# Transformer layer on eight cores: row maxima copied by ScalarE straight into the query rows

## The diff under test

1. The maxima are split into two parts of the fp32r type (`mparts`), not three bf16 parts: 2 small GpSimd operations per unit in place of 4.
2. `turn_max` transposes each group (of two) and each head and half-tile by itself: 8 transposes of 128x2 fp32 per unit in place of 2 of 128x16 bf16.
3. `copy_max` is two ScalarE copies of 2x512 per unit, which write straight into the query rows. `mrows`, `place_max` and their 16 transfers are gone.
4. The blocks' rows move, so that the two maximum rows lie at row 32 of each group of 50 rows. `maxima` now runs over 50 rows too, with zeros in the queries' maximum rows; two transfers (`no_max`) write zeros and ones there for quads 1 to 3, and for quad 0 ScalarE adds the ones as it copies the keys.
5. All 36 `stack` transfers are on SyncE's queue, the low and high parts of a quad in one sequence; GpSimd has none.
6. The four engine orders and the table of PSUM banks are anew; 10 warm-up matmuls instead of 14.

```diff
-KQ = 3 * DH
-KM = KQ + 3
-MR = 16
+MAX_ROWS = 2
+KM = 3 * DH + MAX_ROWS
+BLOCK_AT = (0, DH, 2 * DH + MAX_ROWS)
+MAX_AT = 2 * DH
-WARM = 14
+WARM = 10
...
 PE_ORDER = order("""
-    project-0-0 project-0-1 select-0-0 select-0-1 select-1-0 ... select-3-0 select-3-1 project-1-0 project-1-1
+    project-0-0 project-0-1 project-1-0 select-0-0 project-1-1 select-0-1 select-1-0 ... select-3-0 select-3-1
...
-    project-3-0 project-3-1 maxima-12 maxima-13 turn_max-0 maxima-14 maxima-15 values-2 values-3 values-0 values-1 maxima-16 maxima-17
-    maxima-18 maxima-19 maxima-20 maxima-21 scores-0 maxima-22 maxima-23 scores-1 turn_max-1 products-0 scores-2 maxima-24 maxima-25
+    project-3-0 project-3-1 maxima-12 turn_max-0 maxima-13 values-0 values-1 maxima-14 scores-0 scores-1 values-2 maxima-15 maxima-16
+    scores-2 values-3 maxima-17 maxima-18 scores-3 turn_max-1 maxima-19 maxima-20 maxima-21 products-0 products-1 scores-4 maxima-22
...
 SP_ORDER = order("""
-    ones-1 ones-0 stack-1-0 stack-1-1 load_wo stack-2-0 place_max-0 stack-2-1 place_max-1 place_max-2 load_tokens place_max-3 place_max-4
-    place_max-5 place_max-6 place_max-7 store-0-0 store-0-1 store-1-0 store-1-1
+    no_max stack-1-0 stack-1-1 stack-1-3 stack-1-4 stack-1-2 stack-1-5 stack-2-1 stack-2-2 load_wo stack-2-4 stack-2-0 stack-2-3 stack-2-5
+    load_tokens stack-3-0 stack-3-1 stack-3-4 stack-3-3 stack-3-5 stack-3-2 store-0-0 store-0-1 store-1-0 store-1-1
...
                 elif event[0] == "place_max":
-                    u = event[1]
-                    half, quad = UNIT_ORDER[u]
...
-                    sp.wait_ge(mrow_done, nth(ACT_ORDER, "copy_max", u))
-                    for group in range(GROUPS):
-                        first = ROWS * group + KQ
-                        sp.dma_start(qs[first:first + 3, 2 * quad:2 * quad + 2, TH * half:TH * (half + 1)].bitcast(F32),
-                                     mrows[6 * group:6 * group + 6, u % 2, :].bitcast(F32)).then_inc(mrow_in[u], 16)
...
                 elif event[0] == "split_max":
...
+                    m = negmax[:, u % 2].rearrange("p t (s g) -> p t s g", s=GROUPS)
+                    high, low = (mparts[:, u % 2, :, :, :, n] for n in range(MAX_ROWS))
...
+                    nc.gpsimd.tensor_tensor(high, m, no, ALU.add).then_inc(m_step, 1)
+                    pool.wait_ge(m_step, u + 1)
+                    nc.gpsimd.tensor_tensor(low, m, high.bitcast(F32), ALU.subtract).then_inc(m_split, 1)
...
                 elif event[0] == "copy_max":
-                    copy(mrows[:, u % 2, :], home("turn_max", u).bitcast(BF16)[0:MR, 0:TH]).then_inc(mrow_done, 1)
+                    u, group = event[1:]
+                    half, quad = UNIT_ORDER[u]
+                    first = ROWS * group + MAX_AT
...
+                    copy(qs[first:first + MAX_ROWS, 2 * quad:2 * quad + 2, TH * half:TH * (half + 1)],
+                         home("turn_max", u, group)[0:MAX_ROWS, :].rearrange("p (g n) -> p g n", g=2)).then_inc(mrow_done, 1)
...
                 elif event[0] == "turn_max":
...
-                    for t in range(HT):
-                        last = nc.tensor.transpose(home("turn_max", u).bitcast(BF16)[0:MR, t * P:(t + 1) * P],
-                                                   mparts[:, u % 2, t, :], identb[:, :])
+                    for group in range(GROUPS):
+                        wait_home(pe, "turn_max", u, group)
+                        for g in range(2):
+                            for t in range(HT):
+                                last = nc.tensor.transpose(home("turn_max", u, group)[0:MAX_ROWS, g * TH + t * P:g * TH + (t + 1) * P],
+                                                           mparts[:, u % 2, t, group, g, :].bitcast(F32), ident[:, :])
...
                 elif event[0] == "scores":
...
                     if kt == 0:
-                        if u == 0 or UNIT_ORDER[u - 1][1] == 0 and quad:
-                            pe.wait_ge(ones_in[min(quad, 1)], 16 * GROUPS)
-                        pe.wait_ge(mrow_in[u], 16 * GROUPS)
+                        pe.wait_ge(mrow_done, max(nth(ACT_ORDER, "copy_max", u, b) for b in range(GROUPS)))
```

More of the change, by code:

```diff
@@ L45 @@
 W_SCALE = 1.0 / 127.0
+BLOCK_AT = (0, DH, 2 * DH + MAX_ROWS)
+MAX_AT = 2 * DH
 Q_LOW, K_LOW = 2, 0
 HIGH_BLOCKS, LOW_BLOCKS = (slice(0, 2), slice(1, 3)), (slice(Q_LOW, Q_LOW + 1), slice(K_LOW, K_LOW + 1))
-HIGH_STACKS = [(block, which, group) for block, which in ((0, 0), (1, 0), (1, 1), (2, 1)) for group in range(GROUPS)]
-LOW_STACKS = [(block, which, group) for block, which in ((Q_LOW, 0), (K_LOW, 1)) for group in range(GROUPS)]
+STACKS = ((0, 0), (1, 0), (1, 1), (2, 1), (Q_LOW, 0), (K_LOW, 1))
 UNIT_ORDER = ((0, 0), (1, 0), (0, 1), (1, 1), (0, 2), (0, 3), (1, 2), (1, 3))
@@ L74 @@
[L74 to L81, removed]
@@ new lines @@
+    maxima-23 maxima-24 products-2 products-3 scores-5 maxima-25 maxima-26 maxima-27 scores-6 maxima-28 products-4 turn_max-2 products-5
+    maxima-29 maxima-30 scores-7 products-6 maxima-31 scores-8 scores-9 turn_o-0 maxima-32 products-7 maxima-33 maxima-34 scores-10
+    maxima-35 maxima-36 products-8 turn_max-3 products-9 scores-11 maxima-37 products-10 maxima-38 maxima-39 scores-12 scores-13 products-11
+    maxima-40 maxima-41 maxima-42 products-12 scores-14 maxima-43 maxima-44 turn_max-4 products-13 maxima-45 scores-15 maxima-46 maxima-47
@@ new lines @@
+    products-14 scores-16 scores-17 turn_o-1 turn_o-2 maxima-48 products-15 products-16 scores-18 maxima-49 maxima-50 maxima-51 turn_max-5
+    products-17 maxima-52 scores-19 maxima-53 products-18 scores-20 scores-21 maxima-54 products-19 maxima-55 maxima-56 maxima-57
+    products-20 maxima-58 scores-22 maxima-59 turn_max-6 products-21 scores-23 maxima-60 maxima-61 maxima-62 products-22 scores-24 maxima-63
+    turn_o-4 turn_att-0-0 products-23 scores-25 scores-26 products-24 turn_max-7 turn_o-5 out_proj-0-0 scores-27 turn_att-0-1 products-25
@@ new lines @@
+    products-26 scores-28 scores-29 turn_o-3 out_proj-0-1 scores-30 scores-31 products-27 products-28 products-29 products-30 turn_att-1-0
+    products-31 turn_o-6 turn_x1-0-0 turn_o-7 turn_x1-0-1 out_proj-1-0 turn_att-1-1 gate-0-0 out_proj-1-1 gate-0-2 up-0-0 up-0-2 gate-0-1
+    up-0-1 turn_x1-1-0 turn_x1-1-1 down-0-0-0 down-0-0-1 gate-1-0 gate-1-1 up-1-0 up-1-1 gate-1-2 down-0-1-0 up-1-2 down-0-1-1 down-1-0-0
+    down-0-2-0 down-1-0-1 down-0-2-1 down-1-1-0 down-1-1-1 down-1-2-0 down-1-2-1 down-1-2-2
@@ L92 @@
[L92 to L95, removed]
@@ L102 @@
[L102 to L105, removed]
@@ new lines @@
+    rowmax-32 rowmax-33 rowmax-34 rowmax-35 rowmax-36 rowmax-37 rowmax-38 rowmax-39 rowmax-40 rowmax-41 rowmax-42 rowmax-43 rowmax-44
+    rowmax-45 rowmax-46 rowmax-47 divide-1 rowmax-48 divide-2 rowmax-49 rowmax-50 rowmax-51 rowmax-52 rowmax-53 rowmax-54 rowmax-55
+    rowmax-56 rowmax-57 rowmax-58 rowmax-59 rowmax-60 rowmax-61 rowmax-62 rowmax-63 att_low-0-0 divide-4 divide-5 att_low-0-1 divide-3
+    add_res-0-0 add_res-0-1 stats-0-0 stats-0-1 norm-0-0 norm-0-1 att_low-1-0 divide-6 divide-7 x1_low-0-0 x1_low-0-1 att_low-1-1
@@ L111 @@
+    add_res-1-0 add_res-1-1 stats-1-0 stats-1-1 gated-0-0 hidden-0-0 norm-1-1 norm-1-0 gated-0-2 gated-0-1 x1_low-1-0 x1_low-1-1 hidden-0-1
+    hidden-0-2 gated-1-0 hidden-1-0 gated-1-1 hidden-1-1 gated-1-2 hidden-1-2 add_out-0-0 add_out-0-1 out_stats-0-0 out_stats-0-1
+    add_out-1-0 out_stats-1-0 add_out-1-1 out_norm-0-0 out_stats-1-1 out_norm-0-1 out_norm-1-0 out_norm-1-1
 """)
 POOL_ORDER = order("""
-    v_ones w_low-2 v_low load_ffn-0 split_max-0 stack-3-0 split_max-1 o_low load_ffn-2 load_ffn-3 split_max-2 load_ffn-1 stack-3-1
@@ L135, in holders @@
         return [(name, args[0] // 2)] if args[0] % 2 == 0 else []
-    if name == "scores":
-        return [(name, args[0], b) for b in range(2)]
+    if name in ("scores", "turn_max"):
+        return [(name, args[0], group) for group in range(GROUPS)]
     if name == "products":
@@ L165, in layer_program @@
         ident = sb("ident", [P, P], F32)
-        identb = sb("identb", [P, P], BF16)
         choice = sb("choice", [P, 2, 2, 2, P], F32R)
         zeros = sb("zeros", [P, T], BF16)
-        ones = sb("ones", [3, T], F32R)
+        no_max = sb("no_max", [MAX_ROWS, 2, T], F32R)
+        one_rows = sb("one_rows", [P, 1], F32)
         eps_rows = sb("eps_rows", [P, 2], F32)
@@ L232, in layer_program @@
         v_full, v_done = sem("v_full"), sem("v_done")
-        stacked = [sem(f"stacked{n}") for n in range(QUADS)]
+        stacked, pool_stacked = [sem(f"stacked{n}") for n in range(QUADS)], [sem(f"pool_stacked{n}") for n in range(QUADS)]
         rm_full, rm_free = sem("rm_full"), sem("rm_free")
         m_turned, m_step, m_split = sem("m_turned"), sem("m_step"), sem("m_split")
-        mrow_in = [sem(f"mrow_in{u}") for u in range(UNITS)]
         sc_full, exp_done, pv_done, ot_done = sem("sc_full"), sem("exp_done"), sem("pv_done"), sem("ot_done")
```

(96 more changed lines are left out.)

75 lines of the change are left out of this document (28 added, 47 removed).

## The computation

```python
q, k, v = heads(x @ Wq.T), heads(x @ Wk.T), heads(x @ Wv.T)   # x: 512x256 per core, 16 heads of 16
s = einsum('bhtd,bhsd->bhts', q, k) / sqrt(16)
e = exp(s - max(s, axis=-1, keepdims=True))
att = einsum('bhts,bhsd->bhtd', e, v) / (sum(e, axis=-1, keepdims=True) + 1e-8)
x = layernorm(x + att @ Wo.T + bo)
h = silu(x @ w_gate.T / 127) * (x @ w_up.T / 127)             # 768 hidden
out = layernorm(x + h @ w_down.T / 127)
```

## Where the time went without the edit

| what | value |
|---|---|
| device time, median of 3 runs | 113.33 us (112.69 to 117.05) |
| device time of the profiled execution | 111.95 us |
| span of the slowest core (core 6) in it | 110.2 us |
| spans of the other cores | 106.9 to 109.3 us |
| mean granted TensorE clock, core 6 | 0.881 |
| TensorE matmul busy | 93.9 us (85%) |
| VectorE busy | 71.5 us (65%) |
| ScalarE busy | 56.8 us (52%) |
| GpSimd busy | 41.3 us (38%) |
| VectorE waiting for maxima (L731) before rowmax | 15.5 us |
| ScalarE waiting for scores (L755) before the exponentials | 13.3 us |
| share of SyncE's queue in the chain that ended last | 13% |

### One profiled run, no edit

How to read it: one execution, slowest core, us unless ns; L and a number is a source line. 1 busy time by engine, 2 the same in 40 slices (tenths; PEclk the granted TensorE clock), 3 DMA queues, 4 the chain that set the end, 5 groups by cost and what they waited for, 6 DMA issues and landing times.

```text
span 110.2 us, 2069 instructions; the slowest of 8 cores (106.9 to 110.2 us)
## 1 busy us (share of the span) xinstructions
PE 93.9 (85%) x732; PEld 61.2 (56%) x732; DVE 71.5 (65%) x147; ACT 56.8 (52%) x114; POOL 41.3 (38%) x98
## 2 busy tenths in 40 slices
PE   5996999992059999999989999999999997999800
PEld 2334655580044445553645655657759997899500
DVE  6243599999422855558588998625635796797071
ACT  4038420324036467186788779999983443335200
POOL 6925600884706600802902020200030086157650
PEclk9999999999855555555899999999999999999995
DMA  1960074599993913593000000000000000011002
GB/s 41 254 200 7 15 193 109 120 202 159 132 289 87 210 34 63 181 257 41 0 7 0 6 4 0 4 8 2 0 0 0 6 0 0 6 48 48 0 0 95
DMA packets 6277, 7.79 MB, mean 71 GB/s; under 512 B 940, under 2 KB 4492, under 8 KB 6268
## 3 DMA queue, kind: packets, MB, share of 16 engines
q1 hardware_dynamic: 3084, 4.26, 16.6%
q0 software_dynamic: 3040, 3.15, 15.5%
q10 hardware_dynamic: 144, 0.26, 0.7%
HBM read 4.59 MB, written 0.52 MB: 46 GB/s over the span
## 4 chain that ended last, share of the span: by engine, by line
PE 62%; SPq 13%; DVE 8%; issue 4%; ACT 3%; DMA 3%; POOL 3%; POOLq 1%; DVEq 0%
PE banks_ps L770 18%; PE banks_ps L755 13%; SPq L336 11%; PE banks_ps L731 8%; PE banks_ps L831 7%; PE banks_ps L665 5%; DMA qk<-mrows 3%; POOL hl L468 2%; PE banks_ps L802 2%; PE banks_ps L779 2%; DVE pg L631 2%; PE banks_ps L704 2%; PE banks_ps L684 2%; DVE wvo_in L639 1%; SPq L342 1%
## 5 line engine op out<-in xcount | busy, mean ns | idle before, releaser
L586 DVE TENSOR_REDUCE negmax<-banks_ps 128x1 f32<-128x512 f32 x64 | 40.1, 684 | 15.7 <-PE banks_ps L731 15.5
L517 ACT ACTIVATE e<-banks_ps 128x512 f32<-128x512 f32 x64 | 34.0, 601 | 13.4 <-PE banks_ps L755 13.3
L770 PE MATMUL banks_ps<-e,v 128*32 128x256 f32 x256 | 22.2, 456 | 0.4 <-ACT e L517 0.4
L755 PE MATMUL banks_ps<-qk 51*128 51x256 f32 x128 | 17.1, 364 | 6.1 <-DMA qk<-mrows 5.8
L731 PE MATMUL banks_ps<-qk 48*128 48x512 f32 x64 | 20.0, 513 | 0.4 <-DMA qk<-parts 0.2
L755 PEld LDWEIGHTS banks_ps<-qk 51*128 51x128 f32 x128 | 12.8, 235 | 12.6 <-issue 9.0
L446 POOL TENSOR_TENSOR mparts<-negmax,zeros 128x8 bf16<-128x8 f32 x8 | 1.6, 196 | 36.2 <-DVE negmax L586 36.2
L731 PEld LDWEIGHTS banks_ps<-qk 48*128 48x128 f32 x64 | 9.6, 228 | 6.2 <-DVE negmax L586 3.1
L770 PEld LDWEIGHTS banks_ps<-e,v 128*32 128x32 f32 x256 | 6.9, 119 | 8.7 <-issue 3.9
L468 POOL TENSOR_TENSOR hl<-wvo_in,hh 128x512 fp32r<-128x512 f32 x6 | 7.8, 1292 | 10.2 <-ACT hh L474 10.1
L474 ACT ACTIVATE hh<-wvo_in 128x512 fp32r<-128x512 f32 x6 | 3.8, 630 | 5.7 <-DVE wvo_in L639 5.7
(11 more groups left out here) (96 smaller groups left out, 146.4 us busy)
## 6 DMA issues: line engine op xcount, KB each, us to landing
qk<-parts SPq DMA_DIRECT2D x24, 64.0 KB, 3.9
wgT<-wg POOLq DMA_DIRECT2D x2, 384.0 KB, 4.5
qk<-parts POOLq DMA_DIRECT2D x12, 64.0 KB, 4.0
wuT<-wu POOLq DMA_DIRECT2D x2, 384.0 KB, 5.1
wdT<-wd POOLq DMA_DIRECT2D x2, 384.0 KB, 4.7
wvo_in<-wvo SPq DMA_DIRECT2D x2, 256.0 KB, 5.5
xb<-x_tok SPq DMA_DIRECT2D x1, 512.0 KB, 6.0
out<-x_in SPq DMA_DIRECT2D x4, 128.0 KB, 1.7
```

Source lines behind the costliest of these rows:

```text
L517: nc.scalar.activation(flat(e[:, a % RING, 2 * b:2 * b + 2, :]), home("scores", a, b), ACT.Exp, scale=DH ** -0.5).then_inc(exp_done, 1)
L586: nc.vector.tensor_reduce(negmax[:, u % 2, t, j:j + 1], home("maxima", n), AX.X, ALU.max, negate=True).then_inc(rm_free, 1)
L755: last = mm(home("scores", a, b)[:, j * TH:(j + 1) * TH], ks[rows_of(b, KM), 2 * quad + j, kt * P:(kt + 1) * P], qs[rows_of(b, KM), 2 * qu ...
L770: last = mm(home("products", u)[VC * j:VC * (j + 1), 0:TH], v1[:, kt, 4 * quad + j, :], e[:, a % RING, j, :], start=(kt == 0), stop=(kt == ...
```

## On the chip

Run time went down by 9.3%.

The kernel after took 103.37 us in the median (101.87 to 104.61), the kernel before in the same comparison 114.44 us (112.69 to 117.05): a ratio of 0.907, 95% interval 0.880 to 0.934. In a second comparison the same pair gave 0.899, interval 0.894 to 0.905. The change is faster, by about twice the forecast 5 us, and the time lies just outside the forecast range (104.0 to 113.3).

The account below looks back on a forecast made before the run. Where the change acts, the kernel was taken to wait first and then be bound by TensorE. The terms -6 -0.5 +8 -5, with perhaps 2 us of the 8 falling into waits, gave about -5 us: 108.3 us, range 104.0 to 113.3.

Parts of the forecast that it names:

- Empty time: Before scores-0: TensorE stands empty about 6 us; without the transfers scores start at about 22 us and fill it, -6 us.
- The transposes: TensorE in attention: eight fp32 transposes against two bf16 per unit add about 1.0 us, 8 us over 8 units.
- The second small copy by ScalarE: ScalarE per unit: roughly 0.6 us more, for which it has room in the gap's place.
- The clock: TensorE from 31.2 to 52 us: half clock lasts half as long, about 5 us back, of which 3 to 7 counted.
- Four fewer warm-up matmuls: TensorE's warm-up: four fewer matmuls may give another 0.5 us.
- 2 us of the transposes taken in by waits of TensorE: Of the transposes' added 8 us, perhaps 2 us fall into TensorE's remaining waits.
- The stages behind attention hardly change: Stages behind attention: hardly any change, with no term in the sum.
- The rival, that the clock falls all the same: Attention on TensorE: clock falls anyway, transposes cost about 16 us against 6.5 saved, ending near 118 us; slower: 0.11.

## Afterwards

### Why the direction was right and the size wrong

The prediction forecast 108.3 us, 5 us less than before. The measured time is 103.37 us, a ratio of 0.907 (0.880 to 0.934), about 10 us less than the 113.33 us from which the forecast was counted.

**Main cause.** In the kernel before, the scores wait for transfers that carry the turned maxima into the query rows; TensorE stands empty, and its clock falls to half behind it. With that empty time filled by matmuls of zeros the clock stood at 1.00 from 32 to 40 us on every core, where it had been 0.50 on most, so the empty time brought the low clock on. The direct copy by ScalarE, with orders that use it, removes both. Over the 8 cores, between 12 us and the last products, idle time of TensorE falls from 7.7 to 0.8 us, and what the half clock costs from 8.2 to 0.4 us: 14.7 us together. With the transfers alone put back into the kernel after, its orders otherwise kept, the time rose from 102.42 to 132.45 us (fastest execution 128.25 us), idle time to 15.5 us and the clock's loss to 10.5 us. Against these 14.7 us stand 7.7 us of added work, and 2.0 us more are saved behind attention: 9.0 us of span.

Point by point:

- **Empty time, forecast -6 us: right in the mean.** Measured -6.9 us over the cores; on core 6, from which it was read, -4.9 us (7.3 to 2.4 us), as a wait of 1.96 us for a transfer of rows remained there. The first scores of core 6 started at 20.76 us, forecast near 22; before it was 31.21. The prediction named SyncE's queue as what held them. That was the last wait, but not the only one: with the transfer of unit 0 alone moved ahead in the queue the time fell by 2.2% only (ratio 0.978), as the scores then waited until 28.4 to 29.6 us for a bank of PSUM. ScalarE freed it by a copy of the values, which stood behind its copy of Wo, which waited 4.5 us for Wo to land. With that copy moved too, they started at 25.18 us on core 0, and the ratio was 0.961.
- **The transposes, forecast +8 us: right, if a little high.** The stage's work grew from 52.9 to 60.6 us, by 7.7 us, but not all of it is theirs: by the chains of waits, 64 transposes at 0.12 us less the old 16 at about 0.05 us are 6.9 us, an estimate. The rest was not broken down. Doubling the 64 transposes added 7.0 us of work and cost 5.6 us, so TensorE is the bound there and the term is a real one. The second small copy by ScalarE, forecast at 0.6 us more per unit, was 0.8 us (two of 0.59 us for one of 0.37 us), and no wait of TensorE for ScalarE is left in the stage behind the first maxima.
- **The clock, forecast -5 us: the first step that failed.** The prediction let half of the low stretch remain, with no row for the half. Measured: -7.8 us in the mean, -9.2 us on core 6 (10.9 to 1.7 us), somewhat too much in both, since the count takes every matmul to last twice as long at half clock. Six of 8 cores show no loss in the stage; only cores 1 and 6, with the most idle time (1.8 and 2.4 us), lost 1.7 us each. What stood in the trace of before: the long low stretch began behind the empty one on each core, and the new order filled the empty one. The step took half of 10.4 us; on core 6 most of it came back.
- **Four fewer warm-up matmuls, forecast -0.5 us: not tried alone.** The first reduction of maxima starts at 12.4 us in the mean, before at 13.5 us; a new order of the projections acts on it as well. What this gives is inside the sums above and can't be told apart there.
- **2 us of the transposes taken in by waits of TensorE: too much.** The other terms as written give -3.5 us, and this item made them -5.5, rounded to -5. The new order left 0.8 us of idle time, and the measured terms add up to the -9.0 us of span with nothing taken in; of 7.0 us of doubled transposes 1.4 us were. This error went the other way than the two failed steps, and hid part of them.
- **"The stages behind attention hardly change": the second step that failed.** It was put at nothing without a reason. The new orders there took 2.0 us off. Put alone into the kernel before they brought the tail, from the last products to the end, from 27.8 to 25.8 us in the mean and by nearly as much on every core, and the time from 113.9 to 111.5 us. The sequence was in the trace of before, and the orders were in the diff. The chain of waits of before has TensorE out of it from 87 to 94 us, on a sequence through ScalarE, VectorE and GpSimd:

```profile
90.67 0.68 DVE pg L631
91.38 0.04 issue
91.43 0.70 DVE wvo_in L639
92.15 0.64 ACT hh L474
92.79 0.07 issue
92.86 1.29 POOL hl L468
94.15 0.04 issue
94.20 0.74 PE banks_ps L848 x4
```

  The stretch of core 6 over the same time shows that this was not 7 us of empty TensorE; it was busy for 6.44 us of it, and the sequence cost far less than its length:

```profile
87.00:94.20 7.20, 6.44 (x54) 6.07 (x53) 5.40 (x14) 3.42 (x7) 4.74 (x5) 1.00 0.00 0
```

  The new order computes the second half's `gate` and `up` before the first half's last `down` steps, so no matmul waits for this sequence any more. In the chain of after it is TensorE's from 75.8 to 94.2 us:

```profile
79.37 4.79 PE banks_ps L827 x40
84.16 0.44 PE banks_ps L808 x4
84.60 0.96 PE banks_ps L844 x8
85.56 4.79 PE banks_ps L827 x40
```

- **The rival, that the clock falls all the same and the time ends near 118 us: did not happen.** It gave as its reason that matmuls over 50 rows and 2-column transposes use little of the array. The granted clock was 1.00 on such work in nearly every stretch of after. The Trainium skill, "TensorE: Matmul & The Clock Gate", section "Part 1: The HAM clock gate (the "warmup" mystery)", says that the lower clock is the default and that activity releases it; the fall behind the long empty stretch, on every core of the kernel before, agrees with that; the long low stretch that follows, at 0.50 on core 6 from 31.2 to 52 us with TensorE busy for 20.6 of the 20.8 us, doesn't.

What stays open: how the gain of the attention stage divides between the direct copy and the orders. Neither was shown to do it alone. The new orders with transfers were slower than the kernel before by a factor of 1.16 (1.13 by the fastest executions), but they are not made for transfers. The old orders with two waits moved reached 0.961, but one of these moves made a new wait on GpSimd, which left TensorE empty for 4.5 us on every core and brought the clock to half behind it. So better orders alone may give a good deal more than 0.961, and that most of the gain needs the direct copy is not shown. The direct copy in the old orders was not tried, nor was a full set of orders made for transfers, nor, by themselves, the new order of the projections and the move of quad 3's transfers from GpSimd's queue to SyncE's.

### What to carry to other kernels

When an engine stands empty in a stretch, list everything that its next instruction needs (data, bank, buffer) with the time at which each is ready; the wait that ends last hides the others, and here moving it alone gave 2.2% of a possible 10%. A short hop by transfer between two engines' work (here 0.6 to 0.7 us of issue and 1.7 us or more of landing, 8 times, behind a copy of 0.6 us that is made either way) is dear when the order leaves little else to do: put back, the hops brought 14.7 us of idle time and 10.1 us lost by the clock on top. Read every stage that a diff reorders, and not only the one that its main idea is about.

### What the runs showed that was not expected

- The half clock can last long though TensorE is busy: 20.8 us on core 6 of before (31.2 to 52 us, busy for 20.6 us). In after the same core had an idle time of 1.96 us at 42 to 44 us, was at 0.50 from 46 to 48 us and back at 1.00 from 50 us. An idle time of 2.1 us on core 0, in the kernel with the gap filled, brought no fall.
- The clock also fell once without an empty stretch ahead of it: on core 7 of before it was 0.50 from 18 to 24 us, with TensorE busy for 5.70 of the 6 us from 12 to 18 us. The cause wasn't looked for.
- Plain matmuls of zeros in a gap brought the clock back: on cores 0 and 6, where it had fallen to 0.50 at 28 us, it was 1.00 again from 32 us, while they still ran. They gave no time on the whole: 113.9 us against 113.9 us.
- A ScalarE copy of 2x512 takes 586 ns in the mean, as long as one of 128x512 (598 ns); the 16x256 copy before took 367 ns. Two partitions in place of 128 save nothing here.
- A transpose of a 128x2 tile takes 0.12 us of TensorE's chain, nearly as long as that of a 128x128 tile (0.135 us); the other operand is the identity of 128x128 fp32 in both.
